# The key mask of the fourth attention: a bf16 product of TensorE, or a sum that VectorE takes with the maximum

### What does this kernel compute?

```python
Q = (q_in @ wq + bq).reshape(Bq, Lq, H, DK).transpose(0, 2, 1, 3)
K = (k_in @ wk + bk).reshape(Bq, Lk, H, DK).transpose(0, 2, 1, 3)
V = (v_in @ wv + bv).reshape(Bq, Lk, H, DK).transpose(0, 2, 1, 3)
scores = jnp.einsum('bhqd,bhkd->bhqk', Q, K) / math.sqrt(DK)
scores = jnp.where(mask == 0, jnp.float32(-1000000000.0), scores)   # mask: one row of keys for each sequence
attn = jax.nn.softmax(scores, axis=-1)
out = jnp.einsum('bhqk,bhkd->bhqd', attn, V)
x = layer_norm(x + out.transpose(0, 2, 1, 3).reshape(Bq, Lq, D) @ wo + bo)
```

### Which lines change?

Attention 3 joins the attentions whose mask VectorE adds. Its mask rows are kept in f32 instead of bf16, the 16 mask products on TensorE (4 units x 4 sequences) are gone, VectorE's plain maximum over a bank becomes four fused add-and-minimum instructions that also write the sums to SBUF, and the exponential reads SBUF. A bank of its scores is then held until the maximum, not until the exponential; the SBUF buffer for the probabilities is taken at the maximum. The table of places is another one; most places move by 0 to 5 numbers, a few by more.

```diff
-MASKED_BY_SQUARE = (0, 2)
+MASKED_BY_SQUARE = (0, 2, 3)
...
-        mask_rows, masks_in = sb("mask_rows", [P, BATCH, P], BF16), sb("masks_in", [P, P + BATCH * P], I32)
+        mask_rows, masks_in = sb("mask_rows", [P, BATCH, P]), sb("masks_in", [P, P + BATCH * P], I32)
...
-                    if a == 3:
-                        once(ready_masks, 1)
...
-                                             stop=(c == 1 and a in (2, 5)), skip_group_check=True)
-                            if c == 1 and a in (2, 5):
+                                             stop=(c == 1 and a in (2, 3, 5)), skip_group_check=True)
+                            if c == 1 and a in (2, 3, 5):
                                 last.then_inc(s_scores, 1)
-                    if a in MASKED_BY_LENGTH or a == 3:
+                    if a in MASKED_BY_LENGTH:
                         for i, u in enumerate(units_of(it)):
-                            if a == 3:
-                                rows = slice(COLS * i, COLS * i + 1)
-                                factor, mask = ones_b[rows, :], over_heads(mask_rows[rows, batch(n), :])
-                            else:
-                                rows = slice(COLS * i, COLS * i + UH)
-                                factor, mask = minus_b[rows, :], on_ring(length_mask, "length", n)[rows, :, :]
+                            rows = slice(COLS * i, COLS * i + UH)
+                            factor, mask = minus_b[rows, :], on_ring(length_mask, "length", n)[rows, :, :]
                             pe.matmul(scores_of(u)[:, :], factor, mask, start=False, stop=True,
                                       skip_group_check=True).then_inc(s_scores, 1)
...
-                        else:
+                        elif att(u // UNITS) == 2:
                             once(mask_ready, 1)
                             square = mask_square[:, :]
+                        else:
+                            once(ready_masks, 1)
+                            square = mask_rows[:, batch(u // UNITS), :]
...
```

Of the places, those of attention 3 on TensorE up to its turned probabilities, and on VectorE:

```diff
-        {"K": (380, 412, 492, 526), "XT att": (451, 502, 592, 685), "Q": (461, 506, 599, 692),
-         "S": (472, 517, 625, 698), "TP 0": (536, 583, 667, 801), "V": (545, 576, 648, 675),
+        {"K": (380, 412, 493, 524), "XT att": (451, 502, 592, 685), "Q": (461, 506, 599, 692),
+         "S": (472, 517, 625, 699), "TP 0": (535, 583, 667, 800), "V": (542, 575, 649, 673),
...
-        {"XT att": (454, None, None, None), "max 1": (480, 527, 642, 702), "max 3": (482, 529, 637, 705),
-         "max 0": (488, 541, 630, 706), "max 2": (505, 537, 633, 703), "sums 3": (513, 546, 657, 722),
+        {"XT att": (454, None, None, None), "max 1": (477, 527, 642, 702), "max 3": (482, 531, 630, 705),
+         "max 0": (496, 541, 635, 708), "max 2": (505, 537, 639, 703), "sums 3": (514, 548, 656, 723),
...
```

More of the change, by code:

```diff
@@ L189 @@
          "CT": (None, 168, None, None), "TP 1": (None, None, None, 173)},
[2 rows of a table removed]
[2 rows of a table added]
          "max 3": (183, 211, 298, 347), "TP 2": (191, 232, None, None), "TP 0": (196, None, None, None),
[22 rows of a table removed]
[22 rows of a table added]
+         "LN end att": (885, 871, 976, 1027)},
         {"max 2": (958, 895, 1006, 1057), "max 3": (960, 899, 1008, 1055), "max 0": (962, 902, 1012, 1062),
[3 rows of a table removed]
[3 rows of a table added]
          "E3": (1097, 1082, 1112, 1115), "LN att": (1103, 1091, 1113, 1116), "TP 0": (None, None, None, 1102),
@@ L226 @@
          "seen1": (113, 160, 226, 254)},
-        {"token mask": (115, 161, 228, 256), "q0": (130, 194, 248, 293), "spread": (141, 198, 283, 297),
-         "rstd att": (251, 279, 359, 469), "add ff": (264, 302, 369, 483), "rstd ff": (289, 338, 400, 520)},
-        {"scale 0": (343, 440, 497, 626), "scale 1": (377, 426, 515, 631), "scale 3": (382, 414, 507, 612),
-         "scale 2": (388, 445, 474, 623), "add att": (420, 410, 479, 617), "rstd att": (433, 493, 579, 678)},
-        {"spread": (404, 449, 568, 670), "add att": (457, 511, 686, 714), "scale 3": (524, 561, 662, 751),
-         "scale 0": (531, 575, 654, 777), "scale 1": (538, 556, 658, 716), "scale 2": (547, 572, 683, 746),
-         "rstd att": (595, 636, 733, 828), "add ff": (640, 674, 744, 874), "rstd ff": (666, 710, 797, 889)},
@@ L234 @@
-        {"scale 2": (757, 832, 870, 949), "scale 1": (760, 787, 878, 963), "scale 3": (764, 793, 890, 935),
-         "add att": (766, 784, 836, 1002), "scale 0": (780, 807, 926, 959), "rstd att": (882, 867, 970, 1022)},
-        {"spread": (770, 618, 987, 1026), "scale 3": (999, 914, 1048, 1069), "scale 0": (980, 917, 1056, 1086),
-         "scale 2": (1004, 921, 1053, 1074), "scale 1": (993, 957, 1043, 1079), "add att": (997, 1039, 1093, 1033),
+        {"token mask": (115, 161, 228, 256), "q0": (130, 194, 248, 293), "spread": (141, 198, 282, 297),
+         "rstd att": (251, 279, 359, 469), "add ff": (265, 302, 369, 483), "rstd ff": (289, 338, 400, 521)},
@@ new lines @@
+        {"scale 0": (343, 440, 495, 626), "scale 1": (377, 426, 515, 631), "scale 3": (382, 414, 507, 612),
+         "scale 2": (388, 445, 474, 623), "add att": (420, 410, 479, 617), "rstd att": (433, 490, 580, 676)},
+        {"spread": (404, 449, 568, 678), "add att": (457, 510, 686, 715), "scale 3": (525, 562, 661, 751),
+         "scale 0": (530, 576, 654, 777), "scale 1": (539, 557, 657, 720), "scale 2": (550, 573, 683, 746),
+         "rstd att": (595, 638, 733, 828), "add ff": (640, 681, 744, 874), "rstd ff": (666, 712, 799, 889)},
@@ L238 @@
+        {"scale 2": (757, 832, 870, 950), "scale 1": (760, 788, 878, 963), "scale 3": (764, 793, 890, 936),
+         "add att": (766, 785, 836, 1002), "scale 0": (780, 807, 929, 959), "rstd att": (882, 867, 970, 1022)},
+        {"spread": (769, 618, 987, 1026), "scale 3": (999, 916, 1048, 1069), "scale 0": (980, 920, 1056, 1086),
+         "scale 2": (1004, 924, 1053, 1074), "scale 1": (993, 957, 1043, 1079), "add att": (997, 1039, 1093, 1033),
          "rstd att": (1106, 1096, 1114, 1117)},
```

### What does the profiler show before the change?

The page is one execution under the profiler, slowest core; times in us unless marked ns, Lnnn a source line. Parts: engine busy times, 40 slices in busy tenths (PEclk is TensorE's granted clock), DMA queues, the critical chain, the costliest instruction groups (busy, mean ns, idle before and its releaser), DMA issues.

```text
span 302.4 us, 8478 instructions; the slowest of 8 cores (297.8 to 302.4 us)
## 1 busy us (share of the span) xinstructions
PE 290.0 (96%) x2968; PEld 248.3 (82%) x2968; DVE 239.2 (79%) x776; ACT 212.0 (70%) x654; POOL 132.8 (44%) x204
## 2 busy tenths in 40 slices
PE   7999998999999999999999999999999999999992
PEld 3887786789867887788989899998888898779881
DVE  4499987788899999997867387797545689979786
ACT  1289998274899999997988584981246478457770
POOL 2110241126625676874538233771302514673772
PEclk9999999999999999999999999999999999999998
DMA  6999997000100000400001200000000000000001
GB/s 159 285 299 179 291 318 304 19 2 3 37 2 0 4 0 2 142 1 2 2 1 27 114 4 2 0 3 2 0 2 1 2 0 3 2 2 1 2 3 69
DMA packets 8826, 17.34 MB, mean 57 GB/s; under 512 B 848, under 2 KB 5712, under 8 KB 8144
## 3 DMA queue, kind: packets, MB, share of 16 engines
q1 hardware_dynamic: 8784, 16.80, 18.8%
HBM read 16.28 MB, written 0.52 MB: 56 GB/s over the span
## 4 chain that ended last, share of the span: by engine, by line
PE 89%; ACT 5%; issue 2%; DMA 2%; DVE 1%; POOLq 0%; SPq 0%; POOL 0%; ACTq 0%; DVEq 0%
PE bank L674 54%; PE bank L679 14%; PE bank L808 6%; PE bank L846 4%; PE bank L684 3%; ACT Pr L1008 3%; PE bank L790 3%; PE bank L870 2%; PE bank L835 2%; DMA W<-w_k 2%; ACT Pr L1025 1%; PE bank L821 1%; ACT Pr L1016 1%; DVE stats L1332 0%; DVE bank L1312 0%
## 5 line engine op out<-in xcount | busy, mean ns | idle before, releaser
L1016 ACT ACTIVATE Pr<-bank,nmax 128x128 f32<-128x128 f32 x256 | 71.2, 405 | 21.6 <-DVE nmax L1278 19.6
L1459 POOL TENSOR_TENSOR Pr<-Pr,prec 128x512 f32<-128x512 f32 x64 | 65.6, 1040 | 34.9 <-DVE prec L1291 34.3
L674 PE MATMUL bank<-XT,W 128*128 128x128 f32 x512 | 66.8, 283 | 2.1 <-DMA W<-w_k 0.9
L674 PEld LDWEIGHTS bank<-XT,W 128*128 128x128 f32 x512 | 62.5, 196 | 7.5 <-issue 4.5
L1278 DVE TENSOR_REDUCE nmax<-bank 128x4 f32<-128x512 f32 x64 | 40.8, 682 | 17.2 <-PE bank L821 8.3
L679 PE MATMUL bank<-C,Pr 128*128 128x128 f32 x384 | 53.1, 275 | 0.3 <-ACT Pr L1008 0.3
L1025 ACT ACTIVATE Pr<-bank 128x512 f32<-128x512 f32 x75 | 42.6, 620 | 12.1 <-PE bank L679 11.9
L679 PEld LDWEIGHTS bank<-C,Pr 128*128 128x128 f32 x384 | 43.7, 142 | 6.7 <-issue 3.7
L1431 POOL TENSOR_SCALAR rstd<-mv 128x1 f32<-128x1 f32 x32 | 6.1, 190 | 96.0 <-DVE mv L1337 95.6
L1285 DVE TENSOR_REDUCE psum<-Pr 128x4 f32<-128x512 f32 x64 | 43.1, 674 | 3.6 <-ACT Pr L1016 2.8
L1008 ACT ACTIVATE Pr<-Pr,nmax 128x128 f32<-128x128 f32 x128 | 40.7, 411 | 2.0 <-DVE nmax L1273 1.9
(11 more groups left out here) (118 smaller groups left out, 485.9 us busy)
## 6 DMA issues: line engine op xcount, KB each, us to landing
RV<-row_vec SPq DMA_DIRECT2D x1, 2304.0 KB, 18.8
W<-w_k SPq DMA_DIRECT2D x5, 256.0 KB, 13.2
W<-w_q SPq DMA_DIRECT2D x5, 256.0 KB, 13.5
W<-w_v SPq DMA_DIRECT2D x5, 256.0 KB, 13.1
W<-w_f SPq DMA_DIRECT2D x1, 1024.0 KB, 14.5
W<-w_g SPq DMA_DIRECT2D x1, 1024.0 KB, 17.6
W<-w_k SPq DMA_DIRECT2D x1, 1024.0 KB, 21.0
W<-w_v SPq DMA_DIRECT2D x1, 1024.0 KB, 14.3
```

Source lines behind the costliest of these rows:

```text
L674: last = pe.matmul(dst, a, b, start=(k == 0), stop=(k == len(lhsTs) - 1))
L1016: last = act.activation(p[:, i * P:(i + 1) * P], scores_of(u)[:, i * P:(i + 1) * P], ACT.Exp, bias=nm[:, i:i + 1])
L1459: pool.tensor_tensor(p, p, on_ring(prec, "sums", u)[:, :].unsqueeze(2).to_broadcast([P, UH, P]), ALU.mult).then_inc(p_scaled, 1)
```

### How long did it take before?

| what | before |
|---|---|
| time, median of 3 runs (lowest to highest) | 301.08 us (300.91 to 301.77) |
| the profiled execution: its own time; span of its slowest core | 304.08 us; 302.4 us |
| spans of the eight cores; mean granted TensorE clock | 297.8 to 302.4 us; 0.994 to 0.998 |
| busy over the span: TensorE, VectorE, ScalarE, GpSimd | 290.0 (96%), 239.2 (79%), 212.0 (70%), 132.8 (44%) us |
| the chain that ended last | TensorE 89%, ScalarE 5%, issue 2%, DMA 2%, VectorE 1% |

### Did it help?

The kernel needs nearly the same time, 0.50% more.

The changed kernel takes 302.55 us (median of 20 runs; the kernel before beside it 301.07 us), a ratio of 1.0050 with a 95% interval of 1.0032 to 1.0068. It is slower by 1.0 to 2.0 us. (The ratio is taken over undisturbed runs alone, so it can differ a little from that of the medians.)

The account below looks back on a forecast made before the run. The prediction took TensorE to bound the kernel where the change acts: 301.1 us less 0.9 us of mask products, with about 0.2 us lost again behind VectorE, gives 300.4 us, between 299.0 and 302.2 us.

Parts of the forecast that it names:

- Step 1: Fourth attention, TensorE: four mask products of a sequence cost 0.22 us together; dropping them for four sequences saves 0.9 us.
- Step 2: VectorE's maximum with the mask costs 0.85 us a unit against about 0.6: 0.25 us for each of sixteen, 4 us.
- Step 3: VectorE, idle 11.6 us from 117 to 173 us, absorbs most added work; about 0.2 us lost, recovering after 130 us.
- strongest way to a slower kernel: VectorE's 2 us backlog, 117 to 130 us, idles TensorE: near 302.3 us; slower by over 0.3% had chance 0.21.
- Step 4: ScalarE's exponentials from SBUF spaced about 0.04 us wider each; banks free earlier may shorten one or two waits, 117 to 130 us.
- Step 5: The new order of the work is close to the old one and was given no gain of its own.

### Why was the prediction wrong?

**Main cause.** The prediction said faster, 300.4 us; it is 302.55 us, and 1.0 to 2.0 us slower. The cause is VectorE's longer maximum in the first two sequences of the fourth attention, in a stretch that VectorE's work already filled. With VectorE's mask in those two sequences alone, the stretch from the first to the third sequence's scores takes 34.83 us, as in the changed kernel (34.84) and against 33.42 before. With VectorE's mask in the last two alone it takes 33.45 us, and the kernel's ratio to before is 0.9992. And two kernels that differ in VectorE's maximum alone, plain or with the mask, while the exponential of both reads the bank and TensorE makes no mask product, take 33.33 and 34.84 us for it. In the 19.09 us from the first sequence's scores to the third attention's last ones, VectorE was busy for 18.54 us before. The change gave it 2.0 us of work more there; counted from the first sequence's scores, VectorE came to the end of that work 2.18 us later, and the stretch grew by 1.43 us.

**Step 1, what leaves TensorE leaves the time (0.9 us).** This failed, in size and as a rule. The product of one sequence does take 0.22 us of TensorE's time: its four matmuls, of 376 ns each, run side by side within 0.40 us. The Trainium skill, page "TensorE: Matmul & The Clock Gate", section "Why this matters for your kernels", says that matmuls of few rows placed in different row groups run at the same time, and the trace agrees. But with the product left out and no work added elsewhere, the first-to-third stretch shortened by 0.09 us instead of 0.44, the next one, which holds the third sequence's product, by nothing, and the end of the kernel by about 0.2 us. By these stretches some 0.3 of the 0.9 us were to be had; the time of that kernel, 0.6 us under before with an interval from 1.4 us less to 0.2 us more, is too coarse to say. The prediction took "busy without a gap" from 130 us on, and 12.33 of 13 us ahead of it, for "bounds the kernel". In the kernel before, TensorE was busy for 18.41 of the 19.09 us named above, VectorE for 18.54 and ScalarE for 18.35. TensorE took up a norm at 118.73 us which VectorE had started at 118.12 us, and stood ready for a copy of ScalarE for 0.56 us right behind it. The engines were level there: shortening one of them gave next to nothing, and lengthening the other cost most of what was added.

**Step 2, VectorE's price: 0.25 us a unit, 4 us in all.** Right, or a little low (VectorE's busy time over the span of one core rose by 4.7 us, from 239.5 to 244.2 us): two plain maxima took 1.19 us before (0.60 each) and two with the mask 1.70 us after (0.85 each) on the same core.

**Step 3, the work fits because VectorE is idle for 11.6 of 56 us; about 0.2 us are lost.** This is the step that turned the sign. The idle time was real but lay in the later part, after about 130 us; the prediction itself noted that half of the units fall where VectorE has 0.4 us free for 2 us of new work, and that it "recovers". VectorE did recover: in the 36.23 us from the third attention's last scores to the last sequence's scores it had 2.1 us more to do and was still idle for 8.1. TensorE did not: it takes up at once a norm of VectorE, and what ScalarE and GpSimd make behind VectorE's maxima and reciprocals, and it stood idle for 0.50 us at that norm, 0.17 us at ScalarE's copy and 0.25 us at GpSimd's scaling, none of which occurs before. Those 36.23 us have the same length before and after, so TensorE did not make up what it had lost. The loss of 1.4 us in the stretch stands where 0.2 us was put (1.5 us against the same kernel without any mask). The prediction's "strongest way to a slower kernel" said just this, with 302.3 us, and slower by over 0.3% had a chance of 0.21; it should have been the sum.

**Step 4, ScalarE's wider exponentials and the banks that come free earlier are small.** Right for this stretch, for the two together. With both taken back, ScalarE had 0.75 us less work there and its length stayed as it was, 34.84 us. The end of the kernel grew by 0.25 us, for a reason that stays open, and the ratio to before was 1.0055 against 1.0050.

**Step 5, the order gives nothing of its own.** Right by the trace: 33.44 us for the stretch with the new order alone against 33.42. The ratio of that kernel, 1.0018, has 1 just inside its interval (0.9999 to 1.0037). With the new mask the new order saves 0.12 us of the stretch. The order was the first suspicion, because it moves a copy from VectorE to ScalarE just ahead of the first maxima. It does make TensorE wait for 0.31 us at ScalarE's copy of XT (0.40 us with the new mask), but the stretch is no longer for it.

**What adds up.** The stretch up to the third sequence +1.42 us, the next 0, the end about -0.25 us: +1.17 us, inside the measured 1.0 to 2.0.

### What carries over to other kernels?

Price added work against the idle time of the few microseconds where it lands, not of the stage: before moving work between two engines in a pipelined kernel, lay the stretch out and ask of each result of the receiving engine how soon the bounding engine takes it up. Where that was at once, as here, 1.4 us of 2.0 us of added work came out as a longer stretch, and a later surplus of idle time did not pay it back. And an engine that is "busy 96%" need not be the bound: take the suspected work out altogether, as was done here with the mask, and see how much of its time comes out at the end. The Trainium skill, page "Perfetto Trace Analysis", section "Optimization Strategies", advises to optimize the engines that block the critical path so that the matmul engine keeps going; this change did the reverse, it took 0.9 us of mask products off TensorE and loaded the engine that fed it with 4 us.

### What did the runs show of the hardware that was not expected?

- The exponential of a 128x128 block costs ScalarE no more time from start to end when it reads SBUF instead of PSUM (406 ns against 404), but it takes up more of the engine: 0.317 us of busy time each against 0.279. The Trainium skill, page "VectorE: DVE Perf Modes", section "The TRN2 errata — SBUF-src ops pay a fixed extra latency per instruction", says that SBUF-source instructions of VectorE and ScalarE pay a fixed extra cost each, which shows between instructions. The trace agrees for ScalarE: the difference, 0.038 us, is in the busy time of each and not in its duration.
- VectorE's fused add and minimum over 128x128 from PSUM, with its accumulator read, takes 0.21 us from start to start (0.85 us for four), while one plain maximum over 128x512 takes 0.60 us. Four starts and a second input cost only 0.25 us more for the same data.
- The same stretch between two events of one core agrees to within 0.07 us over eight cores, while the kernel's time spreads by several microseconds from run to run. A difference of 0.1 us in a stretch could be read from one execution; in the time it would have taken many.
